# The start of an attention and FP4 feed-forward kernel, rebuilt, and its scales laid out in lanes

## The edit

There are more filler products on TensorE at the start, and 14 new ones behind the first three projections. The q and k projections of unit 1 are cut into halves of the columns and one half of the contraction, and set between the first eight maxima tiles; the v projection of unit 1 follows tiles 12 to 15. The stacks of unit 0 are filled from three DMA queues instead of two. The flag whether any key is unmasked comes from a reduced mask row and a product with ones, instead of a mask repeated over 128 partitions by a DMA. Part of the seed rows, and their DMA, move from ScalarE to GpSimd. Some work of ScalarE and VectorE is put in another order, and the scales are loaded one duo earlier. The host permutes rows, positions and outputs so that a scale row belongs to every eighth partition instead of 16 neighbours: the outer dimension of the scale load is 16 instead of 8, with as many bytes.

```diff
-WARM = 12
+WARM = 17
 POOL_PAIRS = 2
 EARLY = 2
 TILES = 2 * TT
 AHEAD = 8
-KEEP = 6
+HOLD = 14
+KEEP = 4
...
+        def send_k(eng, u, part, rows, signal):
+
+            for j in rows:
+                for e in range(2):
+                    r = PART_ROWS * j + e
+                    eng.dma_start(k_stack[r:r + PART_ROWS - e:2, e, 4 * u:4 * u + 4, :],
+                                  qk_parts[HALF * e:HALF * e + HALF, u, 2 + part, :]).then_inc(signal, 16)
+
+        def fill_q(eng, u, part):
+
+            eng.wait_ge((qk_hi_s, qk_lo_s)[part], qk_count(u, 0))
+            for j in ((0, 1), (2,))[part]:
+                eng.dma_start(q_stack[PART_ROWS * j:PART_ROWS * j + PART_ROWS, 4 * u:4 * u + 4, :],
+                              qk_parts[:, u, part, :]).then_inc(stack_in[u], 16)
...
-                sp.dma_start(scale_in[:, n % 2], scale_dram[n].unsqueeze(1).broadcast_to(
-                    [SCALE_ROWS, P // SCALE_ROWS, 2, COLS])).then_inc(scales_in[n % 2], 16)
+                sp.dma_start(scale_in[:, n % 2], scale_dram[n].unsqueeze(0).broadcast_to(
+                    [P // SCALE_ROWS, SCALE_ROWS, 2, COLS])).then_inc(scales_in[n % 2], 16)
...
-            fill_k(0)
+            sp.wait_ge(k_fixed, 1)
+            sp.wait_ge(qk_hi_s, qk_count(0, 1))
+            send_k(sp, 0, 0, (0, 2), stack_in[0])
+            sp.wait_ge(q_fixed, 1)
+            fill_q(sp, 0, 1)
             sp.dma_start(scale_f, scales).then_inc(scale_f_in, 16)
-            fill_k(1)
-            sp.wait_ge(q_fixed, 1)
-            fill_q(sp, 1)
-            sp.dma_start(mask_all[:, :], mask[0].partition_broadcast(P)).then_inc(mask_in, 16)
+            sp.wait_ge(qk_hi_s, qk_count(1, 1))
+            send_k(sp, 1, 0, (0, 2), stack_in[1])
+            sp.wait_ge(qk_lo_s, qk_count(1, 1))
+            send_k(sp, 1, 1, (1,), stack_in[1])
+            fill_q(sp, 1, 0)
+            fill_q(sp, 1, 1)
 
             sp.wait_ge(scale_out, 16)
+            maxima_landed(2)
+            load_scales(0)
             maxima_landed(3)
-            load_scales(0)
+            load_scales(1)
             maxima_landed(4)
-            load_scales(1)
-            maxima_landed(5)
             load_packed(2)
             load_packed(3)
+            maxima_landed(5)
+            load_scales(2)
             maxima_landed(6)
-            load_scales(2)
-            maxima_landed(7)
             load_scales(3)
             load_packed(4)
             load_packed(5)
...
+            pool.wait_ge(ones_set, 1)
+            wait_apart(pool, pool_spare, bias_lo_s, 1)
+            nc.gpsimd.tensor_scalar(seed[:, 2, :], ones_row, bias_lo[:, :], None, ALU.mult).then_inc(seed_set, 1)
+            pool.wait_ge(seed_set, 1)
+            pool.wait_ge(mask_set, 1)
+            pool.wait_ge(bias_hi_s, 1)
+            pool.dma_start(seed_dram[0:5], seed[:, 0:5, :].rearrange("b r t -> b (r t)")).then_inc(seed_k_out, 16)
...
+            pool.wait_ge(qk_lo_s, qk_count(0, 1))
+            send_k(pool, 0, 1, (1,), k_low_in)
...
-            act.wait_ge(bias_lo_s, 1)
-            nc.scalar.activation(seed[:, 2, :], ones_row, ACT.Copy, scale=bias_lo[:, :]).then_inc(seed_set, 1)
-
-            act.wait_ge(seed_set, 1)
-            act.wait_ge(mask_set, 1)
-            act.wait_ge(bias_hi_s, 1)
-            act.wait_ge(seed_fixed, 2)
-            act.dma_start(seed_dram[0:5], seed[:, 0:5, :].rearrange("b r t -> b (r t)")).then_inc(seed_k_out, 16)
-            x_high(0)
             act.wait_ge(qk_in, 16)
             w_high(0, 0, 2)
+            x_high(0)
             x_high(1)
             qk_high(0)
-            act.wait_ge(rest_in, 32)
-            w_high(0, 2, 3)
             qk_high(1)
             qk_high(2)
             act.wait_ge(q_fixed, 1)
-            fill_q(act, 0)
+            fill_q(act, 0, 0)
+            act.wait_ge(rest_in, 32)
+            w_high(0, 2, 3)
             w_high(1, 0, 3)
+            codes(0)
             act.wait_ge(v_fixed, 2)
             v_part(0)
+            codes(1)
+            act.wait_ge(scale_f_in, 16)
+            nc.scalar.mul(scale_up, scale_f, CODE_SCALE * W_SCALE).then_inc(scale_big, 1)
             qk_high(3)
-            qk_high(4)
-            codes(0)
-            codes(1)
             max_high(0)
             move_maxima(0)
-            act.wait_ge(scale_f_in, 16)
-            nc.scalar.mul(scale_up, scale_f, CODE_SCALE * W_SCALE).then_inc(scale_big, 1)
+            qk_high(4)
             nc.scalar.mul(scale_far, scale_f, CODE_SCALE * W_SCALE * SPLIT).then_inc(scale_big, 1)
             v_part(1)
...
+            w_low(0, 0, 0, 2)
             x_low(0)
-            w_low(0, 0, 0, 2)
             x_low(1)
+            nc.vector.reduce_max(any_key[:, :], mask_row[:, :], AX.X).then_inc(any_set, 1)
             qk_low(0)
-            w_low(1, 0, 2, 3)
             qk_low(1)
             qk_low(2)
+            dve.wait_ge(any_mm, 1)
+            nc.vector.tensor_scalar(any_scale[:, :], psum[:, 6, 0:1], SCORE_SCALE, None, ALU.mult).then_inc(any_set, 1)
             decode(0)
+            w_low(1, 0, 2, 3)
             w_low(2, 1, 0, 3)
             decode(1)
             for n in range(TILES + AHEAD):
                 reduce_tile(n)
-                if n == TT // 2:
-                    qk_low(3)
-                if n == TT:
-                    qk_low(4)
                 if n == TILES:
                     max_low(0)
-                if n == TILES + AHEAD - 2:
-                    dve.wait_ge(mask_in, 16)
-                    nc.vector.reduce_max(any_key[:, :], mask_all[:, :], AX.X).then_inc(any_set, 1)
-                    dve.wait_ge(any_set, 1)
-                    nc.vector.tensor_scalar(any_scale[:, :], any_key[:, :], SCORE_SCALE, None,
-                                            ALU.mult).then_inc(any_set, 1)
+                    qk_low(3)
+                if n == TILES + TT:
+                    qk_low(4)
...
+            def project_part(n, k, half):
+                u, side, bank, cols = qk_steps[n]
+                part = slice(half * half_t, half * half_t + half_t)
+                for a, b in ((0, 0), (1, 0), (0, 1)):
+                    last = nc.tensor.matmul(psum[:, bank, part], w_16[:, u, side, a, k, :], x_16[:, k, b, part],
+                                            start=(k == 0 and a == b), stop=(k == CK - 1 and b == 1))
+                if half == 1 and k == CK - 1:
+                    last.then_inc(qk_proj, 1)
...
-                    pe.wait_ge(stack_in[d // 4], 16 * 9)
+                    pe.wait_ge(stack_in[d // 4], 16 * (7, 9)[d // 4])
+                    if d == 0:
+                        pe.wait_ge(k_low_in, 32)
...
+            pe.wait_ge(any_set, 1)
+            nc.tensor.matmul(psum[:, 6, 0:1], ones_row[:, 0:P], any_key[:, :], start=True, stop=True).then_inc(any_mm, 1)
+            for n in range(HOLD):
+                nc.tensor.matmul(psum[0:1, 4, :], one, one.broadcast_to([P, T]), start=True, stop=True)
             pe.wait_ge(proj_lo_s, 2)
             for t in range(TT):
                 project_v(0, t)
-            pe.wait_ge(proj_lo_s, 3)
-            for n in range(3, len(qk_steps)):
-                project_qk(n)
             for n in range(KEEP):
                 last = nc.tensor.matmul(psum[0:1, 4, :], one, one.broadcast_to([P, T]), start=True, stop=True)
             last.then_inc(warm_mm, 1)
...
                 max_tile(n)
                 if n == TILES:
                     transpose_maxima(0)
-                if n % 4 == 3:
-                    project_v(1, n // 4)
+                at = n % TT
+                if n == 0:
+                    pe.wait_ge(proj_lo_s, 3)
+                if n < TT:
+                    project_part(3, at % CK, at // CK)
+                elif n < 2 * TT:
+                    project_part(4, at % CK, at // CK)
+                elif n >= 3 * TT:
+                    if at == 0:
+                        pe.wait_ge(any_set, 2)
+                    project_v(1, at)
...
-def by_parity(a, axis):
+def by_lane(a, axis):
 
     shape = a.shape
-    a = a.reshape(*shape[:axis], shape[axis] // 256, 128, 2, *shape[axis + 1:])
-    return a.swapaxes(axis + 1, axis + 2).reshape(shape)
+    a = a.reshape(*shape[:axis], shape[axis] // 256, SCALE_ROWS, P // SCALE_ROWS, 2, *shape[axis + 1:])
+    return a.swapaxes(axis + 1, axis + 3).reshape(shape)
+
+
+def from_lane(a, axis):
+
+    shape = a.shape
+    a = a.reshape(*shape[:axis], shape[axis] // 256, 2, P // SCALE_ROWS, SCALE_ROWS, *shape[axis + 1:])
+    return a.swapaxes(axis + 1, axis + 3).reshape(shape)
+
+
+def byte_rows(a):
+
+    return a.reshape(-1, SCALE_ROWS, P // SCALE_ROWS, a.shape[1]).swapaxes(1, 2).reshape(a.shape)
...
+    gate_w, up_w = (by_lane(given[f"L0_ffn_{n}_W_packed"], 0).T for n in ("gate", "up"))
+    gate_s, up_s = (by_lane(given[f"L0_ffn_{n}_scales"], 0).T for n in ("gate", "up"))
+    down_w, down_s = (by_lane(given[f"L0_ffn_down_{n}"], 0).T for n in ("W_packed", "scales"))
```

(22 more changed lines are left out.)

## What the kernel has to compute

```python
# x (8, 256, 512), mask (8, 512); 16 heads of 16 channels; hidden size 512, MLP 4096
def cond(x, mask, Wq, Wk, Wv, b):          # attention over the 512 positions
    Q, K, V = (heads(einsum('oc,bct->bto', W, x)) for W in (Wq, Wk, Wv))
    att = einsum('bhqd,bhkd->bhqk', Q, K) / sqrt(16) + b[0]
    att = att * m + (1 - m) * -1e30          # m = mask over the keys
    return transpose(softmax(att) @ V)       # (b, 256, 512)

def ffn(y, gate_W, gate_s, up_W, up_s, down_W, down_s):
    Wg, Wu, Wd = (dequant(W, s) for W, s in ...)   # 4-bit codes times one scale per 32 inputs
    gate, up = einsum('th,nh->tn', y, Wg), einsum('th,nh->tn', y, Wu)
    return einsum('tn,hn->th', gelu_tanh(gate) * up, Wd)

x = x + ffn(cond(x, cond_2048, ...), ...)
```

## Where the time went without the edit

| | before |
|---|---|
| time, median of 3 (lowest, highest) | 233.24 us (231.91, 235.75) |
| profiled execution: its time | 233.16 us |
| its span, slowest core (fastest core) | 231.3 us (225.8 us) |
| PE busy, share of the span | 204.9 us, 89% |
| DVE | 167.9 us, 73% |
| ACT | 108.7 us, 47% |
| POOL | 46.3 us, 20% |
| chain of waits, largest shares | PE 77%, DVE 9%, DMA 5%, issue 4% |
| DMA | 21.40 MB, mean 93 GB/s |

### One profiled run, no edit

The page is one execution under the profiler, slowest core; times in us unless marked ns, Lnnn a source line. Parts: engine busy times, 40 slices in busy tenths (PEclk is TensorE's granted clock), DMA queues, the critical chain, the costliest instruction groups (busy, mean ns, idle before and its releaser), DMA issues.

```text
span 231.3 us, 3971 instructions; the slowest of 8 cores (225.8 to 231.3 us)
## 1 busy us (share of the span) xinstructions
PE 204.9 (89%) x1656; PEld 133.2 (58%) x1656; DVE 167.9 (73%) x214; ACT 108.7 (47%) x110; POOL 46.3 (20%) x27
## 2 busy tenths in 40 slices
PE   8386867899959990899999999999999999999994
PEld 2162213222312320469888778877877787788772
DVE  7455399987927989985788998888977887461222
ACT  3423738967726772344654456544565355211120
POOL 8300004940069999020000000000000000000000
PEclk9775879999979997699999999999999999999998
DMA  5539134030423240525245566655666544000002
GB/s 135 170 92 195 45 94 46 2 137 7 114 70 88 79 129 0 128 49 161 44 94 121 136 139 139 145 145 128 135 132 141 122 108 113 23 3 0 3 0 92
DMA packets 8248, 21.40 MB, mean 93 GB/s; under 512 B 1156, under 2 KB 5124, under 8 KB 8230
## 3 DMA queue, kind: packets, MB, share of 16 engines
q1 hardware_dynamic: 7312, 19.80, 35.4%
q10 hardware_dynamic: 598, 0.43, 1.1%
q0 software_dynamic: 320, 0.92, 1.0%
HBM read 18.22 MB, written 1.32 MB: 84 GB/s over the span
## 4 chain that ended last, share of the span: by engine, by line
PE 77%; DVE 9%; DMA 5%; issue 4%; ACT 2%; SPq 2%; ACTq 1%
PE psum L834 12%; PE psum L836 12%; PE psum L835 12%; PE psum L763 7%; PE psum L850 6%; PE psum L849 6%; PE psum L848 6%; DVE maxima L591 5%; PE psum L701 5%; PE psum L747 5%; PE psum L724 4%; DMA q_stack<-max_rows 3%; DMA mask_all<-mask 2%; SPq L249 1%; ACTq L249 1%
## 5 line engine op out<-in xcount | busy, mean ns | idle before, releaser
L834 PE MATMUL psum<-y_hi,w_ring 128*128 128x256 f16 (+1 forms) x288 | 72.5, 262 | 6.5 <-issue 6.5
L836 PE MATMUL psum<-y_hi,w_ring 128*128 128x256 f16 (+1 forms) x288 | 72.6, 262 | 0.0
L835 PE MATMUL psum<-y_lo,w_ring 128*128 128x256 f16 (+1 forms) x288 | 72.6, 262 | 0.0
L591 DVE TENSOR_REDUCE maxima<-psum 128x1 f32<-128x512 f32 x64 | 42.0, 685 | 15.1 <-PE psum L724 14.3
L580 DVE TENSOR_TENSOR w_ring<-code,scale_in 128x3072 f16<-128x3072 f16 x28 | 47.9, 1753 | 2.8 <-PE psum L850 2.7
L452 ACT ACTIVATE p_exp<-psum,any_scale 128x1024 f32<-128x1024 f32 x32 | 35.5, 1117 | 23.4 <-PE psum L747 23.2
L430 ACT CAST code<-code 128x3072 f16<-128x3072 fp8e4 x14 | 38.4, 2748 | 0.0
L834 PEld LDWEIGHTS psum<-y_hi,w_ring 128*128 128x128 f16 x288 | 28.3, 98 | 10.3 <-issue 7.8
L518 ACT CAST in_hi<-inter 128x512 f16<-128x512 f32 x16 | 9.9, 619 | 47.7 <-DVE inter L667 47.7
L836 PEld LDWEIGHTS psum<-y_hi,w_ring 128*128 128x128 f16 x288 | 28.4, 99 | 2.6
L835 PEld LDWEIGHTS psum<-y_lo,w_ring 128*128 128x128 f16 x288 | 28.3, 98 | 2.6
(11 more groups left out here) (71 smaller groups left out, 180.1 us busy)
## 6 DMA issues: line engine op xcount, KB each, us to landing
scale_in<-scale_halves SPq DMA_DIRECT2D x16, 768.0 KB
nibbles<-packed SPq DMA_DIRECT2D x16, 192.0 KB, 8.5
k_stack<-qk_parts SPq DMA_DIRECT2D x12, 64.0 KB, 2.0
w_ring<-scales SPq DMA_DIRECT2D x1, 768.0 KB, 6.0
scale_halves<-w_ring POOLq DMA_DIRECT2D x1, 768.0 KB, 3.6
x_in<-x SPq DMA_DIRECT2D x2, 256.0 KB, 4.5
w_proj<-w_qkv SPq DMA_DIRECT2D x1, 384.0 KB, 6.3
q_stack<-qk_parts ACTq DMA_DIRECT2D x3, 128.0 KB, 3.8
```

Of the source, the lines that this page charges most:

```text
L591: nc.vector.reduce_max(maxima[:, d % 2, column:column + 1], psum[:, 4 + n % 2, :], AX.X).then_inc(max_red, 1)
L834: nc.tensor.matmul(dst, w_hi, y_hi[:, k, rows], start=(k == 0), stop=False)
L835: nc.tensor.matmul(dst, w_hi, y_lo[:, k, rows], start=False, stop=False)
L836: last = nc.tensor.matmul(dst, w_lo, y_hi[:, k, rows], start=False, stop=(k == TT - 1))
```

## A guess before measuring

Hand-overs were taken to bound the first 100 us or so, a full TensorE the rest. Gains of 9.5 (prologue) + 2 (attention loop) + 7 (FFN entry) = 18.5 us gave 214.7 us; predicted 215, between 208 and 223.

## Timing with the edit

Run time went down by 6.4%.

The changed kernel takes 218.12 us, median, against 232.99 us before in the same runs: a ratio of 0.936, 95% interval 0.929 to 0.943. Executions far above the others (here one of 249.85 us) are left out of this and the later ratios. The profiled execution took 217.96 us, its span on the slowest core was 216.1 us.

A forecast was written before the change was run, and what follows sets the result against it.

The forecast's parts named there:

- That only the first 100 us can move, and that gains there reach the end: Whole kernel: hand-overs bound it up to about 100 us, then TensorE is full; gains before that should reach the end.
- First products earlier and at the full clock: Prologue: first 18 projections start near 7.3 us instead of 9.56, about 2 us earlier; fillers keep the clock, up to 2.6 us.
- First maxima tile near 17 us, first exponential at 29 to 30 us, 9.5 us gained in the prologue: Prologue: first tile near 17 us instead of 26.24, first exponential near 29 to 30 instead of 38.93; about 9.5 us gained.
- 2 us from the wait for a maxima DMA in the attention loop: Attention loop: a 2.5 us wait for a maxima DMA queued beside a scale load should shrink, gaining 2 us.
- 7 us at the entry of the FFN: Before the FFN: GpSimd starts near 46 us, finishes near 73; 6 us from TensorE's 6.5 us wait, 1 us from the clock.
- Scales over twice the engines: Scale loads: spread over 16 engines, they should shrink the attention loop's 2.5 us maxima wait, gaining 2 us.
- The strongest way to the other side: Late k stack part from GpSimd's queue, eight maxima waits of 2.5 us behind earlier scale loads: 239 us; slower 0.02.

## Looking back

### Why the prediction was right in its outcome, and where a step failed

The forecast was 215 us, 208 to 223, and faster; 218.12 us was measured. The main cause of the measured gain: TensorE begins the part of the kernel that only it bounds (the last 127 us) 14.9 us earlier, because the attention loop starts earlier (3.9 us) and because the repeated scales reach GpSimd earlier without getting in the way of the loop's own small DMAs (the loop is 4.1 us shorter, the wait ahead of the FFN 5.7 us). Neither part does this alone. With the new layout alone the kernel took 228.63 us, with all but the layout 230.08 us, 4.2 and 2.8 us below the 232.83 us measured beside them; the whole change gave 14.9 us. That the total lies in the range is in part luck: the forecast sum was 18.5 us, the start gave 5.6 us less than its term and the loop 2.1 us more.

- **That only the first 100 us can move, and that gains there reach the end.** Right. From the last transposition of y to the end, the span is 127.0 us before and 126.7 after.
- **First products earlier and at the full clock.** Right. They were forecast near 7.3 us with half the duration, and start at 7.18 us with 2.87 us instead of 5.28. Five more fillers let TensorE's work run almost without a gap into the projections, and the granted clock was 1.00 in that stretch, 0.50 before.
- **First maxima tile near 17 us, first exponential at 29 to 30 us, 9.5 us gained in the prologue.** This step failed on the cores that set the time: 20.75 us, 35.03 us and 3.9 us gained on the slowest one. The sum put nothing for the row of the seeds that the change moved to GpSimd, nor for the order in which two loads then go out. GpSimd took 3.05 us for one row of 512 elements (multiplied by a scalar), for which ScalarE had taken 0.72 us. So the seed DMA and, behind it on the same queue, the last part of the k stack were issued late (13.24 to 14.43 us), just behind the 768 KB of raw scales issued at 12.74 us, and that part landed 6.85 us after its issue. TensorE stood still for 4.85 us, and the granted clock was 0.53 in the next 6.25 us. On six of the eight cores of the same execution the row took 2.45 us, the part was issued ahead of the raw scales, and the first exponential came at 29.41 to 30.77 us, close to the forecast; but the time is that of the slowest core. With that one row made by ScalarE again, the part went out ahead of the raw scales on every core, on the slowest the first tile was at 17.95 us, the clock was 1.00 in the next 6.05 us, the first exponential came at 30.50 us, and the kernel took 213.99 us, 4.1 us less: most of the 5.6 us that this step missed. The neighbouring load is the larger part of the tile's delay, the late issue alone (13.24 us against 12.48 on most of the other cores) the smaller. With the raw scales held back until the part had landed (and, in the same kernel, a later scale load held back too), and with the row still at 3.05 us on the slowest core, the part landed in 4.48 us and the first tile was at 18.38 us, 2.4 us earlier. But ScalarE then waited 5.83 us for the raw scales, and the first exponential came only at 34.30 us: holding the load back moves the wait, issuing the part ahead of it removes it.
- **2 us from the wait for a maxima DMA in the attention loop.** Right in kind, too small: the loop became 4.1 us shorter. Before, TensorE waited 2.5 us there and the granted clock was 0.83 from 60 to 70 us; after, there is no such wait and the clock is 1.00 throughout the loop.
- **7 us at the entry of the FFN.** Right: the wait went from 6.5 to 0.8 us, and the stretch behind it became 1.1 us shorter, 6.8 us in all. GpSimd got its scales at 52.70 us instead of 65.87, not at the forecast 46, since the scales left ScalarE later than forecast (the second product ended at 32.70 us); TensorE was late too, so the two still met within 0.8 us. The load one duo earlier is needed for that: with the loads put back by one duo TensorE waited 5.4 us there, and the kernel took 223.95 us.
- **Scales over twice the engines.** Right. The load reached GpSimd 10.7 us after its issue before and 5.9 us after, and with the layout alone, which took 4.2 us off the kernel, 5.9 us too. The Trainium skill, "DMA: Bandwidth & Descriptors", section "Why a DMA increments its semaphore by 16 and not by 1", says that a DMA uses the largest number of engines up to 16 that divides the slowest dimensions of both sides; that would be 8 for the old form and 16 for the new, and the trace agrees: the mean busy share during the first load was 0.38 before and 0.62 after.
- **The strongest way to the other side: a late k stack, and scale loads that hold up each duo's maxima.** Its first half happened (20.75 us). Its second half did not, but with the old layout and the new prologue it did: there TensorE waited 10.2 us, in four waits, for maxima of 2 KB beside scale loads. Nor does the new layout rule it out. When the raw scales were held back, GpSimd ran 3.6 us ahead on the slowest core, a scale load was issued 0.3 us behind the start of the last maxima DMAs, TensorE waited 3.0 us, and the 2 us won in the prologue were gone in that execution (219.37 us; the five spread from 216.37 to 221.09). With that load held until those maxima had landed, the wait vanished (216.72 us).

What stays open: why GpSimd takes 2.45 or 3.05 us for that row. In the five traces with the row on GpSimd it took 3.01 to 3.05 us on the 13 cores where ScalarE waited at most 0.36 us for the second half of x, and 2.45 us on the 27 where it waited longer; no run measured the operation by itself. Nor did a run separate the parts of the new start (fillers, unit 1 set between the tiles, the key flag). Before, the flag was ready only at 38.83 us, 0.1 us ahead of the first exponential, as its mask reached VectorE by a DMA at 37.95 us; in the changed kernel it is ready at 10.99 us, so a start without the flag's new way may have gained less.

### What to carry to other kernels

Where two paths meet, read both arrival times before and after, and forecast the later one: with the new layout alone TensorE came to the FFN 4.1 us earlier and still waited 5.6 us for GpSimd. Where the time is that of the slowest core, read every core: here six of eight did what was forecast. Before a small operation is moved to an idle engine, look up or measure what that engine takes for that shape, above all when it stands ahead of the same engine's DMA queue. Large loads that are not urgent belong behind small ones that are waited for, and a faster stretch upstream can move a load into a collision that was not there before.

### What the runs showed of the hardware

- One row of 512 elements, float32 to float16 times a scalar, took GpSimd 3.05 us on two cores of the changed kernel and 2.45 us on the other six, against 3.43 us for its subtraction of 128x1536 elements. ScalarE took 0.70 to 0.72 us for the row.
- In the kernel with all but the layout, DMAs of 2 KB issued on ScalarE's queue landed 4.5 to 8.6 us after their issue when a load of 768 KB from SyncE's queue was under way. A part of the k stack on GpSimd's queue landed 6.85 us after its issue beside the load of the raw scales, and 4.48 us with that load held back. The Trainium skill, "DMA: Bandwidth & Descriptors", section "Issuing engines are not separate DMA queues", says that DMAs of all issuing engines end up on the same 16 DMA engines and interleave; these landings agree.
- On the changed kernel's slowest core, after 4.85 us of standing still the granted TensorE clock was 0.53 for 6.25 us of work; on the slowest core of the kernel with the row made by ScalarE, after 1.22 us, it was 1.00.
